# A four-layer graph network on one core: the opening in quarters of four blocks, x in eight parts

## The diff under test

The opening goes by quarters of four blocks rather than groups of eight for the statistics, roots and norms. x comes in eight transfers. All engines' lists for pairs 0 to 13 are new; the product of pair 0 stands ahead of more of the remaining quarters, and score banks are used two at a time until pair 11, not 8. Conversion runs 7 units ahead of the pair, not 10 (unit 21 after pair 13's exponential, where it was unit 19 after pair 8's). alpha and beta are loaded from ScalarE's queue at the start, the ten other parameters between the later units. The gate columns, the roots of the last degrees and the sums for the aggregation come some pairs later, and the first aggregation quarters alternate between chunks 0 and 1.

```diff
@@ -39,22 +39,22 @@
 RING = 4
 PAIRS = NP * NCH
 BANKS = 3
-DUO_BANKS = 9
-CAST_AHEAD = 10
+DUO_BANKS = 12
+STEADY = 14
 EXTRA_CAST_AT = (40, 72)
 SLOTS = 4
 UNIT = N // 4
 TPU = UNIT // 2 // P
 UPC = 4 * BC
 
-SUM_AT = [6, 8, 10, 12, 14]
-HD_AT = [7, 9, 11, 13, 15]
-LOW_AT = [9, 11, 13, 15]
+SUM_AT = [8, 10, 12, 14]
+HD_AT = [9, 11, 13, 15]
+LOW_AT = [11, 13, 15]
 FILL_AT = [27, 28, 29, 30]
 TAIL_AT = [1, 2, 4, 5]
-DEGREES_AT = {(4, 8): (0, 4), (6, 8): (4, 7), (7, 4): (7, 8)}
+DEGREES_AT = {(4, 8): (0, 4), (6, 8): (4, 7), (7, 7): (7, 8)}
 ROOT_AT = {(4, 9): 0, (4, 11): 1, (4, 13): 2, (5, 1): 3, (6, 9): 4, (6, 11): 5, (6, 13): 6,
-           (7, 5): 7}
+           (7, 8): 7}
 
 H_SCALE = 4096.0
 U_SCALE = 16384.0
@@ -71,7 +71,8 @@
 
 QUARTERS = ([(0, q) for q in range(7)] + [(1, q) for q in range(7)] + [(0, 7), (1, 7)]
             + [(c, q) for c in range(2, NCH) for q in range(8)])
-QUARTERS_0 = ([(c, q) for q4 in ((0, 1, 2, 3), (4, 5), (6, 7)) for c in (0, 1) for q in q4]
+QUARTERS_0 = ([(c, q) for q in range(4) for c in (0, 1)]
+              + [(c, q) for q4 in ((4, 5), (6, 7)) for c in (0, 1) for q in q4]
               + [(c, q) for c in range(2, NCH) for q in range(8)])
 QUARTERS_3 = ([(c, q) for q4 in ((0, 1, 2, 3), (4, 5)) for c in (0, 1, 2) for q in q4]
...
-            for n in range(NG):
-                sp.dma_start(x[:, GB * n:GB * (n + 1), :].rearrange("p (c t) f -> p c t f", t=2),
-                             x_view[:, GB // 2 * n:GB // 2 * (n + 1), :, :]
-                             ).then_inc(x_loaded[n], 16)
+            def load_x(q):
+                sp.dma_start(pairs(x[:, BC * q:BC * (q + 1), :]), x_view[:, 2 * q:2 * q + 2, :, :]
+                             ).then_inc(x_loaded[q], 16)
...
+                if n >= SLOTS:
+                    sp.wait_ge(cast_done, n - SLOTS + 1)
...
+                sp.wait_ge(cast_done, n + 1)
...
+            load_x(0)
+            load_x(1)
+            load_x(2)
+            load_x(3)
+            load_unit(0)
+            load_x(4)
+            load_unit(1)
+            load_unit(2)
+            load_x(5)
+            load_unit(3)
+            load_x(6)
+            turn_unit(0)
+            load_x(7)
+            turn_unit(1)
+            turn_unit(2)
+            turn_unit(3)
+            load_unit(4)
+            load_unit(5)
+            load_unit(6)
...
+            params = ((kernel_sb[:, :], l1_kernel), (w_sb[:, :], l2_w),
+                      (embed_top[:, 0, :], embed), (embed_top[:, 1, :], layer[0:D, :]),
+                      (layer_bot, layer[D:2 * D, :]),
+                      (l1_bias_bc, one(l1_bias)), (l2_b_bc, one(l2_b)),
+                      (eb_bc, one(embed_bias)), (lb_bc, one(layer_bias)),
+                      (l1b.rearrange("p (c t) -> p c t", t=2),
+            for n in range(18, UPC * NCH):
                 if n + SLOTS < UPC * NCH:
                     load_unit(n + SLOTS)
                 turn_unit(n)
+                if UPC * 2 <= n < UPC * 2 + N_PARAMS:
+                    dst, src = params[n - UPC * 2]
+                    sp.dma_start(dst, src).then_inc(params_in, 16)
...
-                power(rs0[:, GB * n:GB * (n + 1)], neg_half).then_inc(rstd_ok, 1)
+                power(rs0[:, BC * n:BC * (n + 1)], neg_half).then_inc(rstd_ok, 1)
...
+            act.dma_start(beta_c, one(beta)).then_inc(gates_in, 16)
+            act.dma_start(alpha_c, one(alpha)).then_inc(gates_in, 16)
...
-                if q % 2 == 0:
-                    act.wait_ge(scale_ok, q + 2)
+                act.wait_ge(scale_ok, 2 * q + 2)
...
@@ -530,52 +603,59 @@
...
             cast_unit(0)
+            relu_quarter(2)
             cast_unit(1)
-            relu_quarter(2)
             cast_unit(2)
             relu_quarter(3)
+            put_ut(0)
             cast_unit(3)
             relu_quarter(4)
-            put_ut(0)
             put_ut(1)
+            relu_quarter(5)
+            act.wait_ge(col_ok, 2)
+            exp_pair(0)
             cast_unit(4)
-            relu_quarter(5)
-            act.wait_ge(params_in, 16 * N_PARAMS)
-            a.activation(e_alpha, alpha_c, ACT.Exp, scale=-1.0).then_inc(sig_e, 1)
+            exp_pair(1)
             cast_unit(5)
-            put_ut(2)
-            relu_quarter(6)
-            put_ut(3)
+            exp_pair(2)
             cast_unit(6)
             cast_unit(7)
-            act.wait_ge(col_ok, 2)
...
-                for k in range(GB):
-                    v.bn_stats(st[:, k, :], x[:, GB * n + k, :])
-                dve.drain()
-                for k in range(GB):
-                    v.bn_aggr(mv0[:, GB * n + k, :], st[:, k, :])
-                dve.drain()
-                v.tensor_scalar(rs0[:, GB * n:GB * (n + 1)], mv0[:, GB * n:GB * (n + 1), 1],
+                for k in range(BC):
+                    v.bn_stats(st[:, k, :], x[:, BC * n + k, :])
+                dve.drain()
+                for k in range(BC):
+                    v.bn_aggr(mv0[:, BC * n + k, :], st[:, k, :])
+                dve.drain()
...
@@ -881,56 +964,82 @@
             scale0(0)
             stats0(2)
             scale0(1)
+            stats0(3)
             square_h(0)
+            scale0(2)
+            norm0_in(0)
+            stats0(4)
             square_h(1)
-            norm0_in(0)
-            scale0(2)
-            stats0(3)
+            scale0(3)
             square_h(2)
+            norm0_in(1)
+            norm0_in(2)
             scale_u(0)
+            scale0(4)
+            stats0(5)
+            square_h(3)
             scale_u(1)
-            square_h(3)
-            norm0_in(1)
-            scale0(3)
+            scale0(5)
             low_ut(0)
+            stats0(6)
+            square_h(4)
+            stats0(7)
+            z_pair(0)
             beta_columns()
-            square_h(4)
             low_ut(1)
             scale_u(2)
+            z_pair(1)
+            norm0_in(3)
+            low_pair(0)
+            scale0(6)
+            z_pair(2)
+            low_pair(1)
+            norm0_in(4)
+            z_pair(3)
+            low_pair(2)
             scale_u(3)
             square_h(5)
-            norm0_in(2)
             low_ut(2)
+            norm0_in(5)
+            scale_u(4)
+            low_tile(6)
+            low_ut(3)
...
@@ -943,11 +1052,11 @@
                     att_evac(c - 1)
                 if c and k in TAIL_AT:
                     att_tail(c - 1, TAIL_AT.index(k))
-                if p == 11:
+                if p == STEADY:
                     gate_columns()
-                if p == 13:
+                if p == STEADY + 1:
                     x_minus_h(slice(NP - 2, NP), slice(NB - BC, NB))
...
@@ -1340,28 +1450,46 @@
             turn_u(1)
             scores(0)
             scores(1)
+            scores(2)
+            att_pair(0)
+            scores(3)
             turn_u(2)
+            att_pair(1)
+            att_pair(2)
             turn_u(3)
-            scores(2)
+            scores(4)
+            att_products(6)
             turn_u(4)
-            scores(3)
-            att_pair(0)
-            turn_u(5)
-            att_pair(1)
-            scores(4)
-            att_pair(2)
             scores(5)
-            att_pair(3)
-            turn_u(6)
+            att_products(7)
             scores(6)
             att_pair(4)
             scores(7)
+            scores(8)
             att_pair(5)
...
```

More of the change, by code:

```diff
@@ L214, in program @@
                  "n_cat_ok tanh_in tanh_out ln_in ln_out h2_ok v_ok v_out split_g loop_in loop_out beta_split beta_in "
-                 "x_less x_att").split()
+                 "x_less x_att gates_in").split()
         adj_in = [sem(f"adj_in{n}") for n in range(SLOTS)]
         adj_turned = [sem(f"adj_turned{n}") for n in range(SLOTS)]
-        x_loaded = [sem(f"x_loaded{n}") for n in range(NG)]
+        x_loaded = [sem(f"x_loaded{n}") for n in range(NCH)]
         (params_in, stored, cast_done, ident_ok, sig_e, col_ok, stats_ok,
@@ L226, in program @@
          beta_split,
-         beta_in, x_less, x_att) = (
+         beta_in, x_less, x_att, gates_in) = (
             sem(n) for n in names)
@@ L232, in program @@
         out_view = out.rearrange("(c p t) f -> p c t f", p=P, t=2)
-        N_PARAMS = 12
+        N_PARAMS = 10
         def parts_of(buf):
@@ L276, in turn_unit @@
                                        ).then_inc(adj_turned[n % SLOTS], 16)
-            for n in range(SLOTS):
-                load_unit(n)
-            one = lambda v: v.rearrange("(a n) -> a n", a=1).broadcast_to([P, v.shape[0]])
[L281 to L293, removed]
+            load_x(0)
[9 more added lines that the diff above has]
+            load_x(6)
@@ new lines, in _ @@
+            turn_unit(0)
[6 more added lines that the diff above has]
+            load_unit(6)
+            load_unit(7)
+            turn_unit(4)
+            load_unit(8)
+            turn_unit(5)
+            load_unit(9)
+            turn_unit(6)
```

(235 more changed lines are left out.)

## What the kernel has to compute

```python
def _L0_gnn_ref(t, x, adj, alpha, beta):
    deg = jnp.clip(adj.sum(axis=1), 1.0)
    dis = deg ** (-0.5)
    adj_norm = dis[:, None] * adj * dis[None, :]
    diffusion = adj_norm @ x - x
    norms = jnp.maximum(jnp.linalg.norm(x, axis=-1), COS_EPS)
    sim = x @ x.T / (norms[:, None] * norms[None, :])
    attn = jax.nn.softmax(beta * sim * adj, axis=1)
    return diffusion + jax.nn.sigmoid(alpha) * (attn @ x - x)

h = jnp.maximum(_layernorm(x, axis=-1), 0.0)       # x: 4096 x 128, adj: 4096 x 4096, f32
x = x + _L0_gnn_ref(L0_gnn_t, h, adj, L0_gnn_alpha, L0_gnn_beta)
h = jnp.maximum(_layernorm(x, axis=-1), 0.0)
x = x + _L1_gnn_ref(h, adj, L1_gnn_kernel, L1_gnn_bias, L1_gnn_beta)
h = jnp.maximum(_layernorm(x, axis=-1), 0.0)
x = x + _L2_gnn_ref(h, adj, L2_gnn_W, L2_gnn_b)
h = jnp.maximum(_layernorm(x, axis=-1), 0.0)
x = x + _L3_gnn_ref(h, adj, L3_gnn_embed, L3_gnn_layer, L3_gnn_embed_bias, L3_gnn_layer_bias)
```

## The kernel as it stood

| what | value |
|---|---|
| time, median of 3 runs | 891.37 us (891.27 to 891.92) |
| the profiled execution | 891.12 us, its span 889.1 us |
| busy, share of the span | PE 94%, DVE 73%, ACT 53%, POOL 35% |
| DVE busy from 0 to 36 us | 30.09 us |
| PE busy from 0 to 36 us | 7.51 us |
| DVE and PE busy from 36 to 66 us | 27.48 and 27.85 us |
| first `scores` group, first `att_products` group start | 24.63 us, 41.46 us |
| idle time of PE before 66 us, releaser | 20.98 us VectorE's u, 1.71 u_t, 5.80 and 1.29 an exponential |

### Profiler output for the unedited kernel

The page is one execution under the profiler, slowest core; times in us unless marked ns, Lnnn a source line. Parts: engine busy times, 40 slices in busy tenths (PEclk is TensorE's granted clock), DMA queues, the critical chain, the costliest instruction groups (busy, mean ns, idle before and its releaser), DMA issues.

```text
span 889.1 us, 17869 instructions
## 1 busy us (share of the span) xinstructions
PE 838.3 (94%) x6336; PEld 498.6 (56%) x6336; DVE 645.6 (73%) x1744; ACT 471.1 (53%) x988; POOL 315.4 (35%) x445
## 2 busy tenths in 40 slices
PE   0699999999999999999999999999999999999992
PEld 0367777777777777754444445545455555455451
DVE  7989999999999999972455525434047777746866
ACT  5888888888888887641102101010145555525443
POOL 6844444444554455523121212111023323313221
PEclk9899999999999999999999999999999999999997
DMA  8999999999999996000111000000000000000000
GB/s 246 261 214 290 235 253 241 289 237 238 267 268 258 243 243 141 1 2 1 24 24 24 13 13 1 1 0 1 1 1 1 1 1 1 1 1 25 24 25 25
DMA packets 104783, 91.87 MB, mean 103 GB/s; under 512 B 83072, under 2 KB 88320, under 8 KB 104704
## 3 DMA queue, kind: packets, MB, share of 16 engines
q1 hardware_dynamic: 104704, 90.81, 43.3%
HBM read 69.81 MB, written 2.10 MB: 81 GB/s over the span
## 4 chain that ended last, share of the span: by engine, by line
PE 75%; DVE 15%; ACT 4%; DVEq 2%; issue 2%; POOL 1%; DMA 0%; ACTq 0%; SPq 0%
PE ps_acc L1403 31%; PE ps_acc L1326 17%; PE ps_s L1309 11%; PE ps_t L1403 9%; PE ps_t L1309 5%; DVE e_parts L828 3%; DVE ps_s L821 2%; ACT e_parts L634 1%; DVE adj_t L760 1%; PE ps_s L1433 1%; ACT ez L603 1%; PE ps_s L1468 1%; PE ps_s L1448 1%; DVE bytes L1164 1%; DVE st L738 1%
## 5 line engine op out<-in xcount | busy, mean ns | idle before, releaser
L363 POOL CAST e_parts<-ez 128x512 f16<-128x512 f32 x256 | 159.3, 649 | 175.6 <-ACT ez L515 114.4
L1326 PEld LDWEIGHTS ps_acc<-h_a,e_parts 128*128 128x128 f16 x3072 | 186.0, 97 | 33.1 <-DVE e_parts L828 3.9
L1326 PE MATMUL ps_acc<-h_a,e_parts 128*128 128x129 f16 x3072 | 197.4, 219 | 1.5 <-DVE e_parts L828 1.4
L1403 PE MATMUL ps_acc<-adj_t,stage 128*128 128x512 fp8e4 x896 | 197.8, 379 | 0.0
L828 DVE TENSOR_TENSOR e_parts<-ez,e_parts 128x512 f16<-128x512 f32 x256 | 179.3, 740 | 1.0 <-POOL e_parts L363 1.0
L1403 PE MATMUL ps_acc<-adj_t,h_a 128*128 128x512 fp8e4 x768 | 169.1, 379 | 0.0
L603 ACT ACTIVATE ez<-x,small 128x128 f32 (+1 forms) x96 | 39.5, 482 | 204.9 <-DVE small L1014 204.9
L1403 PEld LDWEIGHTS ps_acc<-adj_t,stage 128*128 128x128 f16 x896 | 87.4, 98 | 99.9
L1309 PE MATMUL ps_s<-u_t 128*128 128x512 f16 x534 | 133.0, 387 | 8.9 <-ACT ez L515 7.1
L490 ACT ACTIVATE bytes<-stage 128x1024 uint8<-128x1024 f32 x128 | 133.8, 1046 | 1.9 <-DMA adj_t<-bytes 1.2
L515 ACT ACTIVATE ez<-ps_s,scal 128x1024 f32<-128x1024 f32 x89 | 107.1, 1204 | 42.3 <-DVE ps_s L821 41.3
(11 more groups left out here) (160 smaller groups left out, 805.5 us busy)
## 6 DMA issues: line engine op xcount, KB each, us to landing
stage<-in_adj SPq DMA_DIRECT2D x128, 512.0 KB, 5.0
x<-in_x SPq DMA_DIRECT2D x4, 512.0 KB, 5.5
adj_t<-bytes SPq DMA_TRANSPOSE x128, 5.2
out<-x SPq DMA_DIRECT2D x8, 256.0 KB, 2.2
u_t<-e_parts SPq DMA_TRANSPOSE x16, 2.5
kernel_sb<-in_L_gnn_kernel SPq DMA_DIRECT2D x1, 64.0 KB, 9.2
w_sb<-in_L_gnn_W SPq DMA_DIRECT2D x1, 64.0 KB, 9.1
embed_top<-in_L_gnn_embed SPq DMA_DIRECT2D x1, 64.0 KB, 8.8
```

The lines of the kernel that those rows point to most:

```text
L363: g.tensor_copy(e_parts[:, HI, at, :], ez[:, at, :]).then_inc(ehi_done, 1)
L1326: last = t.matmul(att_acc[:, b, 0:D + 1], e_parts[:, re, g_s % RING, P * b:P * (b + 1)], h_a[:, s, rh, 0:D + 1], start=(s == 0 and n == 0 ...
L1403: last = t.matmul(acc, h[:, k, r, :], adj_f8[:, k // 2, CW * c:CW * (c + 1), k % 2], start=(k == 0 and r == LO), stop=(k == NB - 1 and r = ...
```

## Timing with the edit

The kernel needs nearly the same time, 0.36% more.

The kernel after takes 894.68 us (median of 6 runs, 894.25 to 895.47), beside 891.48 us before (6 runs, 890.92 to 891.92). The ratio is 1.0036, 95% interval 1.0026 to 1.0047: the change makes the kernel about 3.2 us slower. The profiled execution took 895.47 us, its span is 893.5 us. The two profiled executions are 4.35 us apart (895.47 and 891.12 us) and the medians 3.2 us, so what follows, which is read from these two, shows a little more than the medians do.

The account below looks back on a forecast made before the run. VectorE was taken to bound the opening, until TensorE runs without gaps at 2.64 us a pair. The terms -4 - 1 - 1 + 2 gave -4 us, so 887.4 us, range 884.0 to 891.6.

Parts of the forecast that it names:

- the added rounds: VectorE's opening: four more rounds of small statistics, scale and norm instructions, each 0.15 to 0.17 us, with drains, cost about 2 us.
- the end moves with TensorE's first unbroken stretch: Pairs of score tiles: TensorE runs gapless from about 66 us, 2.64 us a pair; before that VectorE decides.
- VectorE's gaps of 0.8 and 1.6 us: VectorE's opening: these gaps, 1 us at the start and part of 0.7 us of gate columns return, 4 us.
- the first product comes about 5 us earlier: First adjacency product, at 32.91 us: no longer behind squarings, scalings and low parts of u, about 5 us.
- 1 us of the moved work is absorbed among steady pairs: Steady pairs: of the work moved into them, another 1 us should be absorbed.
- the lighter end of the last chunk gives 1 us: Last chunk: one sum and one low part, 1.2 us together, leave it; counted as 1 us gained.
- the strongest way to a slower kernel: New engine order, conversion 7 units ahead: two 3 us stalls give about 893.5 us; slower by over 0.2%: chance 0.13.

## Review

### Why the prediction was wrong

The main cause of the measured outcome: the opening runs at the pace of VectorE, and the change gives VectorE four more rounds of small instructions for statistics, scales and norms. With the rounds of four alone, in the old order, the kernel took 894.93 us, 3.3 us more than before, which is as much as the whole change (3.2 us). With most of the rounds joined again in the new order it took 892.49 us.

The prediction summed up to 4 us faster; in the two profiled executions the last pair comes 3.7 us later. Of the 7.7 us between them, 4.2 are the idle time that was to come back and 2.7 the added rounds: these are the two steps that failed.

- **That the end moves with TensorE's first unbroken stretch, and VectorE decides before it: right.** By 110 us TensorE has done 44 matmuls fewer, worth 3.9 us, and from 200 to 250 us both kernels run alike. With the rounds alone added, the product with the adjacency started 3.28 us later at pair 4 and still 3.29 us later at pair 127: nothing is caught up.
- **That the added rounds cost about 2 us: failed, the cost was too small.** Statistics, scales and norms cost VectorE 4.74 us more up to the product of pair 24, and 3.48 us with the rounds alone in the old order. I counted the small instructions at 0.15 to 0.17 us; undisturbed, one round split in two costs 0.58 us in statistics and scale, of which the batch statistics and the aggregation, which I had left out, are 0.37 us. Four of them are 2.3 us. Then come the norms (1.12 us more in the old order, 1.72 in the new), and small instructions stretched to 0.5 to 1.0 us beside GpSimd.
- **That VectorE's gaps of 0.8 and 1.6 us and 1 us at the start come back for good, 4 us with the gate columns: failed, and the larger miss.** The first statistics start 0.34 us earlier (4.65 for 4.99 us), not 1 us. The next quarter of x then makes VectorE wait 1.14 us, and new waits of 0.98, 0.67 and 0.27 us come later. Up to pair 24 it is idle 7.71 us, where it was 7.44 us, and the gate columns cost 0.08 us less. A gap that a new order closes is gained only if the new order opens none.
- **That the first product comes about 5 us earlier: right in direction (3.79 us), and worth nothing.** The work ahead of it had only moved: 6.87 us pass from the product of pair 3 to that of pair 4, and by pair 9 the lead is gone. With joined rounds the first product came 4.66 us earlier, and the kernel was still no faster than before (ratio 0.9997 to 1.0016).
- **That 1 us of the moved work is absorbed among steady pairs: too much.** The lag, the time by which a product starts later than before, grew from 0.6 us at pair 9 to 5.0 us at pair 18, and from there to pair 64 it fell by 0.4 us, to 4.6 us (a bulge to 6.1 us at pair 44, with a wait of 1.2 us for the adjacency, was gone by pair 50). Leaving out four subtractions of GpSimd took 1.9 us off the kernel after and nothing measurable off the kernel before (891.39 us beside 891.40 us): the new order lets GpSimd block VectorE where it has no slack.
- **That the lighter end of the last chunk gives 1 us: right in size.** The lag falls from 4.6 to 3.7 us between pairs 116 and 127; with the old end and the rounds alone it stays at 3.28 us.
- **That the strongest way to a slower kernel was waits of the new order's own, through conversion only 7 units ahead: wrong cause.** Converting ten units ahead took 895.29 us, no better. VectorE waited once for a converted and transposed unit, 1.2 us. The new order does make waits of its own, but they are those of the third point.

The Trainium skill, "SBUF — State Buffer", section "Who interferes with whom", says that a VectorE instruction with two inputs in SBUF contends with a GpSimd instruction that reads SBUF, that the port pair they share is an exclusive lock, and that issue order decides who blocks. The traces agree that the two contend: the low part reads two SBUF tiles and took 2.59 us a pair beside GpSimd's subtraction and 1.27 us without it. The 1.32 us are more than the 1.09 us that the subtraction lasted, so its length alone doesn't give the size. The same section frees VectorE instructions with at most one SBUF input outside the modes that use two ports; the products and the low parts of u, which read PSUM for one input, took 1.22 to 1.23 and 0.68 us in all of the kernel after.

What stays open: with the rounds joined the products from pair 18 to pair 27 still start 2.2 us later than before, of which 1.2 us are statistics, scales and norms and 1.2 us waits, while the other functions nearly cancel; how much of the dearer low parts (2.0 us) is blocked time isn't known, and a version with eight-block rounds throughout the new order wasn't tried.

### What to carry to other kernels

When one engine is busy without a break, an order that starts the next stage earlier brings nothing unless it takes work or waits off that engine: sum its time by function up to a common point, before and after, and trust that sum more than the start of the first pair. Splitting a stage into smaller rounds adds the fixed part of every small instruction and every drain, so price one whole round from start to start and not by its small instructions. Put the work of an engine that can block it where it waits anyway: the same four subtractions of GpSimd cost 1.9 us in one order and nothing measurable in the other.

### What the runs showed of the hardware

Undisturbed, small VectorE instructions took 0.15 to 0.17 us on four columns as on eight, and GpSimd's power took 1.01 us on four columns and 1.65 us on eight, so halving the columns doubled the total of the first and raised that of the second by a fifth. A block by GpSimd appears in the profile as a longer busy time of the VectorE instruction (2.59 us for 1.27 us) and not as idle time: the window from 36 to 66 us, in which VectorE counts as busy for 28.64 of 30 us, holds this block. Twelve matmuls of 128x512 took from 3.82 to 5.30 us as TensorE's first score group in seven kernels, with a granted clock of 1.00 over them in each trace.
